# Attention probabilities: the high halves transposed by transfers instead of by TensorE

### What is the reference?

```python
q = (x @ wq + bq).reshape(N, H, Dh) * Dh ** (-0.5)     # N = 1250, H = 4, Dh = 128
k = (x @ wk + bk).reshape(N, H, Dh)
v = (x @ wv + bv).reshape(N, H, Dh)
scores = jnp.einsum('ehd,ehd->eh', q[src], k[dst])      # 20000 edges
smax = jax.ops.segment_max(scores, src, num_segments=N)
ex = jnp.exp(scores - smax[src])
denom = jax.ops.segment_sum(ex, src, num_segments=N)
attn = ex / denom[src]
out = jax.ops.segment_sum(attn[:, :, None] * v[dst], src, num_segments=N)
return out.reshape(N, D) @ wo + bo
```

### What does the change do?

The high half of a tile's probabilities is now transposed by one transfer on SyncE's queue, straight from SBUF to SBUF, into one of three slots. TensorE transposes the 10 blocks of the low half only, and VectorE copies all 10 in one instruction; ScalarE copies none. SyncE issues a tile's transfer when the values of three tiles earlier are computed (`o_ready`, started at `NT`) and the high half is written (`e_hi`). ScalarE overwrites a high half only when its transfer has landed, and TensorE waits for the landing before the values. The loads of the weights stay on the same queue: those of the next head go out before a head's ten transfers, those of the two MLP weights after the last head's. A few semaphores elsewhere are merged.

```diff
+    NT = 3
-        turned = psum[:, 3 * 512:6 * 512].bitcast(F16)[:, 0:2 * TILES * P]
+        turned = psum[:, 3 * 512:5 * 512].bitcast(F16)[:, 0:TILES * P]
-        pT = sb("pT", [P, 2, 2, TILES, P], F16)
+        pT_room = sb("pT", [P, (NT + 2) * TILES * P], F16)
...
+        def turns(it, t, slots=NT):
+            return it * 16 * len(range(t % slots, TILES, slots)) + 16 * (t // slots + 1)
...
+            def turn_probs(it):
+                for t in range(TILES):
+                    hold(sp, S["o_ready"], it * TILES + (t + 1), S["passed_sp"])
+                    hold(sp, S["e_hi"], it * TILES + (t + 1), S["passed_sp"])
+                    sp.dma_start_transpose(pT_hi[:, t % NT], parts[:, t % NP, 0, :]).then_inc(hi_turned[t % NT], 16)
...
+                for h in range(HEADS - 1):
+                    load_head(L, h + 1, h + 1)
+                    turn_probs(L * HEADS + h)
                 load(L, 4, [raw[:].rearrange("p (k n) -> p k n", k=KT)], [square("wo", L)])
...
+                turn_probs(L * HEADS + HEADS - 1)
                 load(L, 5, [raw[:].rearrange("p (k n) -> p k n", k=KT)], [square("m_w1", L)])
                 load(L, 6, [raw[:].rearrange("p (k n) -> p k n", k=KT)], [square("m_w2", L)])
...
-                    dve.wait_ge(S["p_turned"], it * 3 * TILES + (3 * t + 3))
-                    dve.tensor_copy(pT_flat[:, t % 2, FULL * P:], turned[:, FULL * P:]).then_inc(S["p_lo"], 1)
+                    dve.wait_ge(S["p_turned"], it * TILES + (t + 1))
+                    dve.tensor_copy(pT_lo[:, t % 2].rearrange("p b n -> p (b n)"), turned).then_inc(S["p_lo"], 1)
...
-                def turned_hi(t):
-                    act.wait_ge(S["p_turned"], it * 3 * TILES + (3 * t + 1))
-                    act.activation(pT_flat[:, t % 2, 0:FULL * P], turned[:, 0:FULL * P], ACT.Copy
-                                   ).then_inc(S["p_hi"], 1)
...
                         if i >= NP:
-                            act.wait_ge(S["p_turned"], it * 3 * TILES + 3 * (i - NP + 1))
+                            act.wait_ge(hi_turned[i % NT], turns(it, i - NP))
+                            act.wait_ge(S["p_turned"], it * TILES + (i - NP + 1))
...
-                    for c in range(3):
-                        if t == 0:
-                            pe.wait_ge(S["v_sum"], it + 1)
-                        elif c == 0:
-                            pe.wait_ge(S["p_hi"], it * TILES + t)
-                        elif c == 1:
-                            pe.wait_ge(S["p_lo"], it * TILES + t)
-                        for j in range(c * FULL, min(c * FULL + FULL, 2 * TILES)):
-                            b = j % TILES
-                            ins = pe.transpose(turned[:, j * P:(j + 1) * P],
-                                               parts[:, t % NP, j // TILES, b * P:(b + 1) * P], ident_half[:])
-                        ins.then_inc(S["p_turned"], 1)
+                    if t == 0:
+                        pe.wait_ge(S["v_sum"], it + 1)
+                    else:
+                        pe.wait_ge(S["p_lo"], it * TILES + t)
+                    for b in range(TILES):
+                        ins = pe.transpose(turned[:, b * P:(b + 1) * P], parts[:, t % NP, 1, b * P:(b + 1) * P],
+                                           ident_half[:])
+                    ins.then_inc(S["p_turned"], 1)
...
                 def values(t):
-                    pe.wait_ge(S["p_hi"], it * TILES + (t + 1))
+                    pe.wait_ge(hi_turned[t % NT], turns(it, t))
                     pe.wait_ge(S["p_lo"], it * TILES + (t + 1))
...
+            pe.sem_inc(S["o_ready"], NT)
```

More of the change, by code:

```diff
@@ L236, in prepare @@
         cols_out = sem("cols_out")
-        ident_ready = sem("ident_ready")
         sort_const = sem("sort_const")
@@ L345, in _ @@
                                pattern=[[1, EP]], channel_multiplier=-1).then_inc(sort_const, 1)
-            pool.memset(ident[:], 0.0).then_inc(ident_ready, 1)
-            pool.wait_ge(ident_ready, 1)
+            pool.memset(ident[:], 0.0).then_inc(sort_const, 1)
+            pool.wait_ge(sort_const, 7)
             pool.affine_select(out=ident[:], in_=ident[:], compare_op=ALU.not_equal, fill=1.0, base=0,
-                               pattern=[[-1, P]], channel_multiplier=1).then_inc(ident_ready, 1)
+                               pattern=[[-1, P]], channel_multiplier=1).then_inc(sort_const, 1)
             pool.iota(columns[:], [[1, PAD]], base=0, channel_multiplier=0,
@@ L657, in _ @@
         def _(pe):
-            pe.wait_ge(ident_ready, 2)
+            pe.wait_ge(sort_const, 8)
             pe.wait_ge(small_in, 64)
@@ L718, in attention_layers @@
     V_SETS = [range(a, min(a + 4, TILES)) for a in range(0, TILES, 4)]
-    FULL = 8
     LAG = 3
     NP = 3
+    NT = 3
     W_USES = 7
@@ L771, in attention_layers @@
         oT = halves[:, 0:4 * 2 * HEADS * P].rearrange("p (s a h n) -> p s a h n", s=4, a=2, h=HEADS)
-        pT_flat = pT[:].rearrange("p s a b n -> p s (a b n)")
-        w_m1 = pT[:].rearrange("p s a b n -> p (s a b n)")[:, 0:2 * KT * D].rearrange(
-            "p (a k d) -> p a k d", a=2, k=KT)
+        pT_hi = pT_room[:, 0:NT * TILES * P].rearrange("p (s b n) -> p s b n", s=NT, b=TILES)
+        pT_lo = pT_room[:, NT * TILES * P:].rearrange("p (s b n) -> p s b n", s=2, b=TILES)
+        w_m1 = pT_room[:, 0:2 * KT * D].rearrange("p (a k d) -> p a k d", a=2, k=KT)
         w_m2 = w_o
-        names = ("start passed_pool passed_dve passed_pe raw_in w_scaled w_hi w_ready "
+        names = ("start passed_pool passed_dve passed_pe passed_sp raw_in w_scaled w_hi w_ready "
                  "bv_in bv_ready ob_in ob_free ob_added recip_ready qk_lo "
@@ L780, in attention_layers @@
                  "res_ready res_free bias_ready proj_ready qk_hi v_sum v_hi v_lo s_ready best_ready "
-                 "shift_ready exp_ready inv_ready e_hi e_lo p_turned p_hi p_lo o_ready o_out o_turned o_hi o_lo "
+                 "shift_ready exp_ready inv_ready e_hi e_lo p_turned p_lo o_ready o_out o_turned o_hi o_lo "
                  "mlp_ready hidden h_zero h_hi h_ready")
         S = {n: sem("g_" + n) for n in names.split()}
+        hi_turned = [sem(f"g_hi_turned_{n}") for n in range(NT)]
+        def turns(it, t, slots=NT):
+            return it * 16 * len(range(t % slots, TILES, slots)) + 16 * (t // slots + 1)
         block = ctx.enter_context(nc.Block())
@@ L795, in square, with load_head @@
                 return io["L0_gnn_" + name][bass.ds(L, 1), :, :].rearrange("a (k p) n -> p (a k) n", p=P)
-            with sp.Fori(0, LAYERS) as L:
[L798 to L810, removed]
+            def load_head(L, h, use):
+                load(L, use, [raw[:, n * KT * DH:(n + 1) * KT * DH].rearrange("p (k c) -> p k c", k=KT)
+                              for n in range(3)],
+                     [io["L0_gnn_" + w][bass.ds(L, 1), :, h * DH:(h + 1) * DH].rearrange("a (k p) c -> p (a k) c", p=P)
+                      for w in ("wq", "wk", "wv")])
@@ new lines, in turn_probs @@
+            def turn_probs(it):
[3 more added lines that the diff above has]
+                    sp.dma_start_transpose(pT_hi[:, t % NT], parts[:, t % NP, 0, :]).then_inc(hi_turned[t % NT], 16)
+            with sp.Fori(0, LAYERS) as L:
+                load_head(L, 0, 0)
+                sp.wait_ge(S["res_free"], L * 2 * TILES + 1)
+                sp.dma_start(bv_rows[:], io["L0_gnn_bv"][bass.ds(L, 1), :].partition_broadcast(P)
+                             .rearrange("p a n -> p (a n)")).then_inc(S["bv_in"], 16)
+                sp.wait_ge(S["ob_free"], L * 2 + 1)
+                sp.dma_start(out_bias[:], io["L0_gnn_bo"][bass.ds(L, 1), :].partition_broadcast(P)
+                             .rearrange("p a n -> p (a n)")).then_inc(S["ob_in"], 16)
+                for h in range(HEADS - 1):
+                    load_head(L, h + 1, h + 1)
+                    turn_probs(L * HEADS + h)
@@ L1001, in turned_rest @@
                 def turned_rest(t):
-                    dve.wait_ge(S["p_turned"], it * 3 * TILES + (3 * t + 3))
-                    dve.tensor_copy(pT_flat[:, t % 2, FULL * P:], turned[:, FULL * P:]).then_inc(S["p_lo"], 1)
+                    dve.wait_ge(S["p_turned"], it * TILES + (t + 1))
+                    dve.tensor_copy(pT_lo[:, t % 2].rearrange("p b n -> p (b n)"), turned).then_inc(S["p_lo"], 1)
                 def out(t):
                     dve.wait_ge(S["inv_ready"], it * TILES + (t + 1))
-                    dve.wait_ge(S["o_ready"], it * TILES + (t + 1))
+                    dve.wait_ge(S["o_ready"], it * TILES + (NT + t + 1))
                     dve.tensor_scalar(attended[:, t, bass.ds(H * DH, DH)], o_bank[t % 2][:, 0:DH],
@@ L1139, in head @@
                 it = L * HEADS + H
-                def turned_hi(t):
-                    act.wait_ge(S["p_turned"], it * 3 * TILES + (3 * t + 1))
-                    act.activation(pT_flat[:, t % 2, 0:FULL * P], turned[:, 0:FULL * P], ACT.Copy
```

(25 more changed lines are left out.)

### Where does the old version spend its time?

The page is one execution under the profiler, slowest core; times in us unless marked ns, Lnnn a source line. Parts: engine busy times, 40 slices in busy tenths (PEclk is TensorE's granted clock), DMA queues, the critical chain, the costliest instruction groups (busy, mean ns, idle before and its releaser), DMA issues. The chain is left out here.

```text
span 2433.8 us, 51436 instructions
## 1 busy us (share of the span) xinstructions
PE 2115.1 (87%) x19715; PEld 1468.5 (60%) x19715; DVE 1722.3 (71%) x3651; ACT 1228.1 (50%) x1775; POOL 847.7 (35%) x498
## 2 busy tenths in 40 slices
PE   4667389999989999989999999999994499999994
PEld 2222157777457777547777546777643177777773
DVE  9999865556865666875655785555787477878784
ACT  7541446666226666216666326666421156666661
POOL 1020154446444556455554356444531300000003
PEclk9978689999999999999999999999996599999997
DMA  8100000001000000000000010000101658878784
GB/s 284 32 15 1 22 14 14 13 22 36 14 23 14 13 22 19 31 23 14 13 22 18 18 32 19 8 6 22 36 1 43 230 191 283 285 246 294 263 276 150
DMA packets 151651, 187.64 MB, mean 77 GB/s; under 512 B 14012, under 2 KB 108790, under 8 KB 151476
## 3 DMA queue, kind: packets, MB, share of 16 engines
q1 hardware_dynamic: 148276, 175.02, 21.6%
q0 software_dynamic: 3200, 10.24, 1.3%
HBM read 154.18 MB, written 22.03 MB: 72 GB/s over the span
## 5 line engine op out<-in xcount | busy, mean ns | idle before, releaser
L853 POOL TENSOR_TENSOR gnn_work<-gnn_work 128x1250 f16<-128x1250 f32 x160 | 409.6, 2570 | 469.8 <-ACT gnn_work L1160 469.8
L988 DVE CUSTOM_DVE_ANT_0 gnn_work<-gnn_psum,log_count 128x1250 f32<-128x1250 f32 x160 | 233.6, 1460 | 180.6 <-PE gnn_psum L114 171.8
L114 PE MATMUL gnn_psum<-gnn_qk 128*128 128x512 f16 (+1 forms) x1440 | 280.1, 340 | 20.2 <-DVE gnn_best L988 16.1
L114 PE MATMUL moe_bank<-moe_rowsT,moe_w_gu 128*128 128x256 f16 (+1 forms) x3264 | 293.4, 252 | 3.8 <-DVE moe_w_gu L1776 2.4
L1152 ACT ACTIVATE gnn_work<-gnn_work,gnn_shift 128x1250 f32<-128x1250 f32 x160 | 213.4, 1334 | 159.9 <-DVE gnn_shift L991 159.9
L114 PE MATMUL gnn_psum<-gnn_v,gnn_pT 128*128 128x128 f16 x4800 | 292.2, 219 | 0.0
L114 PEld LDWEIGHTS moe_bank<-moe_rowsT,moe_w_gu 128*128 128x128 f16 x3264 | 265.1, 98 | 33.7 <-DVE moe_w_gu L1776 4.5
L114 PEld LDWEIGHTS gnn_psum<-gnn_v,gnn_pT 128*128 128x128 f16 x4800 | 274.4, 98 | 0.0
L114 PE MATMUL gnn_psum<-gnn_yT,gnn_w_qkv 128*128 128x512 f16 (+1 forms) x1152 | 215.8, 348 | 7.6 <-issue 7.6
L114 PE MATMUL gnn_psum<-gnn_w_o,gnn_work 128*128 128x512 f16 x960 | 215.7, 379 | 3.4 <-DVE gnn_work L1098 3.4
L114 PEld LDWEIGHTS gnn_psum<-gnn_qk 128*128 128x128 f16 x1440 | 132.4, 98 | 140.1 <-DVE gnn_best L988 21.6
(11 more groups left out here) (301 smaller groups left out, 3553.6 us busy)
## 6 DMA issues: line engine op xcount, KB each, us to landing
moe_raw<-in_L_ffn_gate_up_proj SPq DMA_DIRECT2D x136, 512.0 KB, 7.5
moe_raw<-in_L_ffn_down_proj SPq DMA_DIRECT2D x68, 512.0 KB, 9.0
gnn_raw<-in_L_gnn_m_w SPq DMA_DIRECT2D x8, 1024.0 KB, 5.1
slot_rows_out<-moe_o_rows SPq DMA_DIRECT2D x27, 256.0 KB, 2.4
slot_rows_in<-zero_rows SPq DMA_DIRECT2D x13, 512.0 KB
log_count<-zero_rows SPq DMA_DIRECT2D x12, 512.0 KB, 15.4
moe_rows<-slot_rows_in SPq DMA_DIRECT2D x10, 512.0 KB, 4.3
gnn_raw<-in_L_gnn_wq SPq DMA_DIRECT2D x16, 256.0 KB, 2.9
```

The costliest lines, as they stand in the source:

```text
L114: ins = pe.matmul(out, stationary(a, k), moving(b, k), start=k == 0 and i == 0, stop=k == n_k - 1 and i == len(PASSES) - 1)
L853: pool.tensor_tensor(parts[:, t % NP, 1, 0:NODES], probs[:, t % NP, 0:NODES], parts[:, t % NP, 0, 0:NODES], ALU.subtract).then_inc(S["e_lo ...
L988: dve.tensor_tensor_reduce(probs[:, t % NP, 0:NODES], scores, log_count[:, t, :], 1.0, 2 * MASKED, ALU.add, ALU.max, slot).then_inc(S["bes ...
```

### How long did it take before?

| what | before |
|---|---|
| time, median of 3 (lowest to highest) | 2434.76 us (2429.47 to 2434.98) |
| profiled execution: time / span | 2435.56 us / 2433.8 us |
| busy: TensorE, VectorE, ScalarE, GpSimd | 2115.1, 1722.3, 1228.1, 847.7 us |
| granted TensorE clock, mean | 0.938 of full speed |
| transposes of the halves (L1292), 3200 | 204.9 us busy |
| ScalarE's copy of 8 blocks (L1143), 160 | 162.1 us busy |
| VectorE's copy of 12 blocks (L1004), 160 | 153.1 us busy |

### What was predicted before the run?

TensorE was taken to bound attention: ten fewer transposes a tile save 0.64 us, 102 us over 160 tiles, of which three quarters, 77 us, count. 2435 - 77 = 2358, rounded to 2355 us, range 2325 to 2490.

### What happened to the run time?

The edit saved 3.1% of the run time.

The changed kernel takes 2358.37 us (median of 4, 2355.3 to 2362.99) beside 2434.05 us for the kernel before: a ratio of 0.9694 (95% interval 0.9674 to 0.9715), 75.7 us less. The profiled execution took 2362.99 us, with a span of 2361.2 us, 72.6 us less than the span before.

The account below looks back on a forecast made before the run.

Parts of the forecast that it names:

- The size of a block: TensorE's transposes in attention: one block costs 24.8 / 386 = 0.064 us, so ten fewer save 0.64 us a tile, 102 us over 160 tiles.
- The share that arrives: Three quarters of the 102 us, 77 us, were counted, because head starts and ends wait on other engines.
- ScalarE's copy, called off the path: ScalarE's copy of transposed blocks in attention, 1.01 us, goes too, but was taken to lie off the path.
- 1.3 us of idle time before the transposes: In two heads of attention, TensorE was read to wait 1.3 us in all before its transposes.
- The price of the transfer: One transposing transfer of 320 KB per tile is added; a line through ordinary transfers gave a landing in 3.1 us.
- a room of 9.2 us: With three slots and a period of 3.74 us, three periods leave 9.2 us for a transfer's landing.
- The rival: Transposition slows the transfer to a 15 us landing: period 5.7 us, 160 tiles end near 2645 us; chance of slower 0.32.
- The late load of the first MLP weight: The first MLP weight loads only after a layer's last transfer, costing some us each in four layers.

### Why was the prediction right?

The kernel went from 2434.05 to 2358.37 us, and 2355 us with a range of 2325 to 2490 was forecast. The main cause is the one it named: TensorE set the pace of attention and lost ten of a tile's twenty transposes. When only those ten blocks were put back on TensorE, transfers and all else kept, the kernel took 2426.62 us. That is 68.3 of the 75.7 us, and the period of a tile went from 3.82 back to 4.37 us.

- **The size of a block.** The prediction divided the busy time of all transposes by their count, 0.064 us, and so took 0.64 us per tile, 102 us in all. Measured, ten blocks less are 0.56 us (1.28 us for a run of twenty, 0.72 us for a run of ten), so a full sum is 160 times 0.56, 90 us. These two runs fit 0.16 us per run and 0.056 us per block; the quotient spreads the 0.16 us over the blocks, although it stays however many are left. This term was too big by an eighth.
- **The share that arrives.** It took three quarters of the sum for the ends of heads and layers, by judgement. The trace shows where the rest stays. A head's first transpose falls where TensorE waits for VectorE's maximum anyway (the interval is 3.47 to 3.48 us both before and after), the second saves 0.43 us, and the others 0.56 us each. That makes 4.9 us of a head's possible 5.6. The measured head agrees: it took 65.23 us before, 64.75 us with the blocks put back and 59.85 us in the changed kernel, so 4.90 us a head are TensorE's blocks.
- **ScalarE's copy, called off the path.** Its handover was not off the path. In the kernel before, TensorE waited 16 times for it, 6.9 us in all, because ScalarE rounded the next weights ahead of the copy. The prediction missed this step, although the row that it read for its 1.3 us of idle time before the transposes put 1.1 us of that down to this copy. The handover cost 0.48 us in each of 12 heads and 0.90 us in each of 4, about 9 us in the profiled executions. In the totals, 6.0 us stayed away when the blocks came back, against the kernel before on the same chip, and 7.4 us against the first median. It happens to make up for part of the block's overpricing. ScalarE's load alone was nearly off the path: with a copy of the same size back on ScalarE for 112 tiles, waited for by nobody, the kernel took 2357.89 us, though in the last head of each layer it delayed TensorE by about 2 us, which shorter stretches elsewhere in that run concealed.
- **The price of the transfer.** No row showed a transposing transfer; from ordinary ones 3.1 us were estimated, within a room of 9.2 us. It landed in 3.4 us and no instruction waited for one. The room came from the slots: with one instead of three, TensorE waited 232.4 us before its values, the period became 5.41 us and the kernel took 2677.3 us. The rival, a landing of 15 us with the same arithmetic, was sound in form, but its condition did not hold. While it moves, the transfer shows about 200 to 220 GB/s. The Trainium skill, "Advanced Engine Details and Errata", section "X-Bar Transpose (TRN2)", calls such transfers as fast as regular ones and expects 350 to 400 GB/s; the rows of this trace stay well below that, and the measurement decides. The Trainium skill, "DMA: Bandwidth & Descriptors", section "Latency and other measured facts", also has 261 GB/s, measured on one kernel with a non-contiguous middle dimension; this trace is nearer to that figure.
- **The late load of the first MLP weight, "some us each in four layers".** It was there. Up to a layer's first output product the changed kernel gained 1.69 us (12.78 instead of 14.47 us after the last maximum). In the first layer it then lost 1.37 us of it, since ScalarE's rounding of the late weight (1.91 us) stood ahead of an output copy. Over the four layers TensorE's waits for such an output tile grew from 2.2 to 9.3 us, some 1.8 us a layer. With that load issued ahead of the last transfer instead, these waits fell back to 2.2 us, but the last landing stretched to at most 6.7 us, TensorE waited 8.5 us in all for it, and the time stayed at 2359.13 us.

So 2358 us was the sum of a block priced an eighth too high, a handover that was missed, and a discount of a quarter that was not derived. The first two partly cancel, and that the total came out within a microsecond or so of the sum is luck. What stays open: the stretch between the third and the fourth layer took 5.55 us longer than before, at a granted clock of 0.93 instead of 0.96. In the changed kernel's four executions the mean clock was 0.933 to 0.938. The clock goes with the difference, but no run shows what lowers it; with the same attention loop, the longest such stretch can lie elsewhere (with ScalarE's copy put back it was the one between the second and the third layer, 150.24 us).

### What carries over to other kernels?

Work can leave the engine that sets the pace for the DMA engines even if the transfer takes nearly a whole period, as long as there are enough slots for its landing; count periods of room, not the price alone. Price removed matmuls by the difference between a long and a short run of them, or by the distance between their starts, not by busy time over count. And look for waits that occur once per outer step, where an engine off the path does an odd job ahead of a handover: its mean load doesn't show them. Compare stretches as well as totals: with ScalarE's copy put back, 8 us lost at the ends of layers did not show in the total, because other stretches were shorter.

### What did the runs show of the hardware?

**The transposing transfer.** One of 128 by 1280 float16 from SBUF to SBUF moved at 200 to 220 GB/s, kept SyncE's queue for 1.34 us of issue (median) and landed in 3.4 us. Issued behind a load of 1 MB it took up to 6.7 us, and TensorE waited 1.65 to 2.48 us for it. The value matmuls beside it were not slowed: thirty took 1.84 us with and without it.

**The granted clock after short idle times.** With one slot for the transposed halves instead of three, TensorE was idle for 1.41 and 1.42 us in the two periods before, and for 2.17 us before the values at 812.09 us. By stretch, the rows give its length, the busy time of TensorE's matmuls, its weight loads, VectorE, ScalarE and GpSimd (x: instructions), then the granted clock, the DMA share and GB/s:

```profile
806.00:812.00 6.00, 3.91 (x49) 3.03 (x49) 3.51 (x9) 2.46 (x3) 4.78 (x2) 1.00 0.48 59
812.00:816.00 4.00, 3.91 (x34) 3.04 (x35) 0.54 (x2) 2.56 (x3) 3.40 (x2) 0.62 0.00 0
816.00:824.00 8.00, 6.05 (x72) 4.52 (x70) 4.94 (x13) 2.91 (x4) 2.56 (x1) 0.98 0.43 82
```

For a few microseconds the granted clock was 0.62 on the mean, which means part of the stretch at the lower level of 1.2 GHz. The same thirty value matmuls took 2.64 us instead of 1.85, and nine score matmuls 2.66 us instead of 1.75. The mean clock of the whole run was 0.910 instead of 0.934. So here an idle time cost more than itself, which fits that this kernel took longer than the sum of landing, values and handover said; how much of the excess it is was not measured. The length of a single wait does not decide it: with the MLP weight's load issued ahead of the last transfer, thirty value matmuls took 3.00 us behind a wait of 2.32 us in the first layer, and 1.84 us behind a wait of 2.48 us in the third.
